# Two blocks on one core: q and k stored by parts, marks on GpSimd, half of the first tile copied from its bank

## The chip, the cores and the metric

The kernel runs on one core of a Trainium2 chip. Its engines go through instruction streams of their own and meet at semaphores: TensorE (PE in the profile; PEld loads its weights), VectorE (DVE), ScalarE (ACT), GpSimd (POOL) and SyncE (SP), which here issues the DMAs. The metric is the device time in us of one execution, taken as the median of several runs.

## The reference

Two attention blocks work on x of 8 sequences, 1024 positions and 256 features, each behind a layer norm and with a residual sum. The first has 16 heads of 64 (4 for keys and values), rotary positions, a causal mask and a top-64 filter on each row of scores. The second has 16 heads of 16 without a mask and normalizes over the queries of a key; two normalizations and a GELU follow.

```python
scores = jnp.where(causal_mask, NEG_INF, einsum(q, k) / sqrt(64))          # first block
threshold = top_k(scores, 64)[0][..., -1:]
scores = jnp.where(scores < threshold, NEG_INF, scores)
x = x + (softmax(scores) @ v) @ Wo.T
...
attn = softmax(einsum('bqd,bkd->bkq', q, k) / sqrt(256))                   # second block
z = einsum('bkq,bkv->bqv', attn, v) @ Wo
x = x + gelu(l2(l2(z) @ Wff))
```

## The kernel before

The loop runs over the 8 sequences. Within one, every engine has its order written out by hand; nothing is planned at run time. A **head** of the first block has 8 tiles of 128 rows; tile i has (i + 1) x 128 columns, 128 to 1024, because of the causal mask.

For the 64th largest value of each row of tiles 1 to 7, VectorE makes a guess from the mean and variance of the scores (`first_guess`); ScalarE counts how many values lie above it (`count`); two corrected guesses follow (`second_guess`, `third_guess`), and the third is counted too. What lies above the third guess, the limit, is then moved out of the way, and VectorE looks through the rest for its 16 largest values (`take_window`: max, replace, max). Their place in order is known from the count, so `choose` picks the 64th. `flags` has TensorE add up in how many rows that went well; where a row failed, `search_again` finds its threshold by eight rounds. Tile 0 needs no guess: `first_tiles` takes the lower half of it (rows 64 to 127) of two heads at once, from the buffer `firsts`, into which `set_aside` copies each head's half out of SBUF (line 997).

How values are moved out of the way: in tile 1, GpSimd compares with the limit and multiplies by -3e38 (`mark_first`, line 884), and adds the scores to that mark (line 887). In tiles 2 to 7, ScalarE computes a steep ramp, Relu(2^27 (x - limit)) (`lift_over`, line 718), and GpSimd subtracts it from the scores (line 894). Limits stand in `limit` (tile 1) and `lift` (tiles 2 to 7), made at the end of `third_guess` (lines 1105 and 1107).

VectorE's stream is the long one. In its step j it has the variances of head j, the windows of head j - 1 in three groups between the guesses of head j, then `choose` (j - 1), `third_guess` (j), which ends in the limit of head j, in some steps the sum of an output (`add_out`, line 1216), the flags, and the tail: for each tile the product of exponentials with "score is at least the threshold" (`probabilities`, line 1190, two inputs in SBUF), the copy of head j + 1's scores out of PSUM with their maxima (`take_scores`, line 990) and their moments (line 1023). In the tail of every second step come `first_tiles`. GpSimd works in the same order: sums of a rotation (`add_ropes`, lines 866 and 872), then the limit's wait and the seven tiles. GpSimd takes a head's tiles after VectorE has searched all tiles of the head before it, since both use the buffer `rest`; VectorE searches tile i once GpSimd has counted up `z_done` for it.

In the **second block** q and k are projected in 4 units of 128 rows (8 heads each; two units of q, two of k). Each number is split into three bfloat16 parts (`a` = 0, 1, 2; lines 1296 and 1298: cast, subtract, cast, subtract), and a score is the sum of eight of the nine products of parts. For that, eight copies of 16 rows lie on top of each other in the partitions, q's parts in the order 0 0 0 1 1 1 2 2 and k's as 0 1 2 0 1 2 0 1. Before, the DMAs write these stacks to DRAM (lines 399 and 402, eight stores of 256 KB for each unit), all splits of one step for all units first, and then two loads for each head bring them back (lines 411 and 412). A chunk has 4 heads; two chunks have buffers. TensorE's tiles (line 613) go key block by key block through the 4 heads of a chunk, so its first four tiles wait for one head's loads each. VectorE takes each tile's maximum (line 1313), ScalarE its exponentials (line 800), and TensorE sums values (line 626).

## Time and profile before

| | |
|---|---|
| median of 3 runs | 9952.11 us (9942.56 to 9954.87) |
| the profiled execution | 9962.16 us, its span 9960.4 us |
| DVE busy | 7548.3 us (76%), 17492 instructions |
| PE busy | 6379.5 us (64%), granted clock 0.786 of full speed in the mean |
| ACT busy | 6028.8 us (61%) |
| POOL busy | 2246.9 us (23%) |
| DMA | 198.41 MB, 20 GB/s in the mean |

The profile is of one execution. Busy time is the time in which an engine had an instruction running; waits for semaphores and DMA issues do not count. The bracket at the end of a timeline row is the idle time in front of it and what ended that.

### The profile page before, as it was taken

Reading aid. Unit: us, or ns where it says so; the run is one execution under the profiler, and the core shown is the slowest. Engines: PE = TensorE matmul, PEld = TensorE weight load, DVE = VectorE, ACT = ScalarE, POOL = GpSimd, SP = SyncE. Lnnn points to the kernel's source line nnn. Section 1 sums busy time; section 2 is a strip of 40 time slices with the busy share of each in tenths; the row PEclk is TensorE's granted clock in tenths of the full one; section 3 lists DMA queues with packets and bytes.
Section 4 is the critical chain, followed back from the end, with each engine's and each line's share of the span. In section 5 each row is a group of like instructions: output and inputs, shape, how many; then the busy total and the mean of one; then the engine's idle time right before and its main releaser. Section 6 shows DMA issues by size and latency. Waiting matters only on the chain. (4 is left out here: it accounts for less than half of the span.)

```text
span 9960.4 us, 118118 instructions
## 1 busy us (share of the span) xinstructions
PE 6379.5 (64%) x30080; PEld 3879.7 (39%) x30080; DVE 7548.3 (76%) x17492; ACT 6028.8 (61%) x11888; POOL 2246.9 (23%) x1615
## 2 busy tenths in 40 slices
PE   5665766566666575566756657566675666666666
PEld 3444244341444423344234442344423444144441
DVE  7886678766788667788758887588776887678876
ACT  4665666556566565556646666465665665656656
POOL 2331033210223102222022320232202331032310
PEclk7787878678778787777877779777787787877778
DMA  0001100001000110000100001000010000100001
GB/s 24 5 5 41 43 4 9 2 36 48 4 5 5 42 41 4 5 5 2 68 17 5 5 2 68 17 5 5 2 68 17 5 6 26 55 6 5 5 20 54
DMA packets 99505, 198.41 MB, mean 20 GB/s; under 512 B 7552, under 2 KB 24320, under 8 KB 98560
## 3 DMA queue, kind: packets, MB, share of 16 engines
q1 hardware_dynamic: 98688, 189.50, 5.4%
q8 instruction: 270, 4.42, 0.2%
q14 instruction: 547, 4.48, 0.1%
HBM read 113.98 MB, written 75.50 MB: 19 GB/s over the span
## 5 line engine op out<-in xcount | busy, mean ns | idle before, releaser
L703 ACT ACTIVATE sign<-big,guess 128x256 bf16<-128x256 f32 (+6 forms) x2688 | 2188.7, 820 | 237.7 <-DVE guess L1052 224.2
L483 PE MATMUL banks<-kT,qT 128*128 128x512 f32 (+3 forms) x3072 | 1527.8, 630 | 895.8 <-DVE big L990 678.6
L516 PE MATMUL banks<-v,probT 128*128 128x64 f32 x9216 | 1322.5, 298 | 629.4 <-ACT probT L730 629.4
L894 POOL TENSOR_TENSOR big<-big 128x384 f32<-128x384 f32 (+5 forms) x768 | 1544.3, 2045 | 340.2 <-ACT big L718 340.2
L516 PEld LDWEIGHTS banks<-v,probT 128*128 128x128 f32 x9216 | 1294.8, 219 | 699.7 <-ACT probT L730 492.9
L1313 DVE TENSOR_REDUCE nmax<-banks 128x1 f32<-128x1024 f32 x1024 | 1216.1, 1215 | 294.5 <-PE banks L613 287.8
L800 ACT ACTIVATE big<-banks,nmax 128x1024 f32<-128x1024 f32 x1024 | 1128.8, 1114 | 232.6 <-PE banks L626 186.5
L483 PEld LDWEIGHTS banks<-kT,qT 128*128 128x128 f32 x3072 | 629.3, 238 | 1524.0 <-DVE big L990 859.9
L730 ACT ACTIVATE probT<-banks 128x512 f32<-128x512 f32 (+3 forms) x1536 | 687.5, 487 | 774.8 <-PE banks L503 773.7
L1190 DVE SCALAR_TENSOR_TENSOR big<-big,thr 128x128 f32<-128x128 f32 (+7 forms) x1024 | 1087.8, 1069 | 84.3 <-ACT big L710 45.0
L443 PE MATMUL banks<-xnT,w 128*128 128x512 f32 x1536 | 823.7, 698 | 422.9 <-DVE big L990 415.4
L747 ACT ACTIVATE spread<-mean_var 128x7 f32<-128x7 f32 x128 | 26.8, 210 | 1709.5 <-DVEq L1039 1709.5
L613 PE MATMUL banks<-big 128*128 128x512 bf16 x2048 | 652.5, 409 | 456.0 <-ACT big L800 236.9
L990 DVE TENSOR_SCALAR_CACHE_REDUCE big<-banks 128x128 f32<-128x128 f32 (+7 forms) x1024 | 768.3, 750 | 120.5 <-PE banks L486 115.5
L503 PE MATMUL banks<-ident,big 128*128 128x128 f32 x4608 | 813.0, 318 | 71.5 <-DVE big L1190 71.5
L884 POOL TENSOR_SCALAR big<-big,limit 128x256 f32<-128x256 f32 x128 | 146.5, 1144 | 2933.2 <-DVE limit L1107 2933.2
L1115 DVE MAX8 window<-big 128x8 f32<-128x256 f32 (+6 forms) x896 | 731.8, 817 | 69.5 <-DVE mean_var L1036 39.1
L1119 DVE MAX8 window<-big 128x8 f32<-128x256 f32 (+6 forms) x896 | 741.9, 828 | 30.9
L1117 DVE MATCH_REPLACE8 big<-window,big 128x256 f32<-128x256 f32 (+6 forms) x896 | 724.9, 809 | 0.0
L503 PEld LDWEIGHTS banks<-ident,big 128*128 128x128 f32 x4608 | 666.1, 179 | 115.0 <-DVE big L1190 90.1
L710 ACT ACTIVATE big<-big,nbias 128x128 f32<-128x128 f32 (+7 forms) x1024 | 696.4, 764 | 1.4
L718 ACT ACTIVATE big<-big,lift 128x384 f32<-128x384 f32 (+5 forms) x768 | 606.6, 871 | 118.1 <-DVE lift L1105 118.1
(128 smaller groups left out, 8138.3 us busy)
## 6 DMA issues: line engine op xcount, KB each, us to landing
q_stack<-big SPq DMA_DIRECT2D x128, 256.0 KB, 2.6
k_stack<-big SPq DMA_DIRECT2D x128, 256.0 KB, 3.0
big<-q_stack SPq DMA_DIRECT2D x128, 256.0 KB
big<-k_stack SPq DMA_DIRECT2D x128, 256.0 KB
w<-in_w SPq DMA_DIRECT2D x32, 832.0 KB, 4.5
x_in<-in_x SPq DMA_DIRECT2D x8, 1024.0 KB, 7.7
wo<-in_wo SPq DMA_DIRECT2D x32, 256.0 KB, 2.7
out<-acc SPq DMA_DIRECT2D x8, 1024.0 KB, 5.4
```

What stands on the lines that cost most here:

```text
L443: last = nc.tensor.matmul(score[s_slot(*use)][:, m * HALF:(m + 1) * HALF], w1[:, c, w:w + P], xnT[:, c, n * HALF:(n + 1) * HALF], start=(c ...
L483: nc.tensor.matmul(score[s_slot(*use)][:, a:e], qT[:, h // 2, i * P:(i + 1) * P], kT[:, h % 2, a:e], start=True, stop=(e < n))
L503: last = nc.tensor.transpose(turn[t_slot(*use)][:, (m % 4) * P:(m % 4 + 1) * P], tile(expo, i)[:, m * P:(m + 1) * P], ident[:, :])
L516: last = nc.tensor.matmul(pv[j % 2][:, i * DH:(i + 1) * DH], probT[:, i % 2, m, :], v1[:, j // GH % 2, m, :], start=(m == 0), stop=(m == i))
L703: nc.scalar.activation(sign[:, n % 2, 0:(i + 1) * P], xs(j, i), ACT.Sign, bias=guess[:, j % 2, m, i:i + 1], accum_out=signs[:, j % 2, m, i ...
L800: nc.scalar.activation(exp2[:, t % EXPS, :], score2[t % RING2][:, :], ACT.Exp, bias=nmax2[:, t:t + 1], accum_out=sum2[:, t:t + 1]).then_in ...
L894: nc.gpsimd.tensor_tensor(tile(rest, i), xs(j, i), tile(rest, i), ALU.subtract).then_inc(z_done, 1)
L990: nc.vector.tensor_scalar(xs(j, i), score[s_slot(*use)][:, 0:(i + 1) * P], 1.0, None, ALU.mult, ALU.max, accum_out=rowmax[:, j % 2, i:i + ...
L1115: nc.vector.max(window[:, i - FIRST, 0:8], r).then_inc(vec_step, 1)
L1119: nc.vector.max(window[:, i - FIRST, 8:16], r).then_inc(topz_done, 1)
L1190: nc.vector.scalar_tensor_tensor(out=tile(expo, i), in0=xs(j, i), scalar=thr[:, j % 2, i:i + 1], in1=tile(expo, i), op0=ALU.is_ge, op1=ALU ...
L1313: nc.vector.tensor_reduce(nmax2[:, t:t + 1], score2[t % RING2][:, :], AX.X, ALU.max, negate=True).then_inc(nmax2_ready, 1)
```

## The change

Three things are changed. In the second block each part is stored once (12 stores of 256 KB in place of 32); the loads repeat it. For each head three groups of copies (3, 3 and 2) are loaded by two DMAs each: one reads one part of q and repeats it, one reads the parts of k one after the other. The units go in the order q0, k0, q1, k1 (`UNITS`), each is split in full before the next, and the loads of chunks 0 and 1, which need the first two units alone, are issued before the last two are stored. The parts of the last two units stand in `rope` and `work`, since the exponentials overwrite the place of the others.

In the first block the marks of GpSimd are made for all of tiles 1 to 7 by the compare and multiply that tile 1 had; `lift_over` goes from ScalarE, the buffer `lift` from VectorE, and with it a test in `choose` that the threshold is above zero. The order of the last operations of `choose` changes too. And the lower half of tile 0 is copied into `firsts` out of its PSUM bank at once after its scores (line 995 after the change), and the copy frees the bank.

```diff
+UNITS = [(u % 2) * (N_RAW // 2) + u // 2 for u in range(N_RAW)]
+PAIR = N_RAW // 2
...
-        parts = big[:, 0:6 * S].bitcast(BF16).rearrange("p (u a s) -> p u a s", a=PARTS, s=S)
+        pieces = [big[:, k * HALF:(k + 1) * HALF].bitcast(BF16) for k in range(PAIR * PARTS)]
+        pieces += [rope[:, k // 2, k % 2, :].bitcast(BF16) for k in range(4)]
+        pieces += [work[:, k * HALF:(k + 1) * HALF].bitcast(BF16) for k in range(2)]
+
+        def part(u, a):
+            return pieces[u * PARTS + a]
...
-                for a in range(PARTS):
-                    for u in range(N_RAW):
-                        sp.wait_ge(split_step, b * (4 * N_RAW) + (SPLIT_AT[a] * N_RAW + u + 1) + ONE)
-                        hold(sp)
-                        rows = slice(u % (N_RAW // 2) * P, (u % (N_RAW // 2) + 1) * P)
-                        if u < N_RAW // 2:
-                            for n in range(PARTS * a, min(PARTS * (a + 1), STACK)):
-                                sp.dma_start(q_stack[n, rows, :], parts[:, u, a, :]).then_inc(parts_stored, 16)
-                        else:
-                            for n in range(a, STACK, PARTS):
-                                sp.dma_start(k_stack[n, rows, :], parts[:, u, a, :]).then_inc(parts_stored, 16)
+                def store_parts(pair):
+                    for u in range(pair * PAIR, (pair + 1) * PAIR):
+                        first = UNITS[u] % (N_RAW // 2) * P
+                        for a in range(PARTS):
+                            sp.wait_ge(split_step, b * (4 * N_RAW) + (4 * u + SPLIT_AT[a] + 1) + ONE)
+                            hold(sp)
+                            dst = q_parts if UNITS[u] < N_RAW // 2 else k_parts
+                            sp.dma_start(dst[a, first:first + P, :], part(u, a)).then_inc(parts_stored, 16)
+
+                def load_chunk(c):
+                    for h in range(CH):
+                        at = (c * CH + h) * DH2
+                        done = head_loaded[c % 2][h]
+                        for n in range(0, STACK, PARTS):
+                            m = min(PARTS, STACK - n)
+                            to = slice(n * DH2, (n + m) * DH2)
+                            sp.dma_start(qst[c % 2][to, h, :],
+                                         q_parts[n // PARTS:n // PARTS + 1, at:at + DH2, :].broadcast_to(
+                                             [m, DH2, S])).then_inc(done, 16)
+                            sp.dma_start(kst[c % 2][to, h, :], k_parts[0:m, at:at + DH2, :]).then_inc(done, 16)
+
+                store_parts(0)
+                sp.wait_ge(parts_stored, b * (16 * STORES) + 8 * STORES)
+                hold(sp)
+                load_chunk(0)
+                load_chunk(1)
+                store_parts(1)
                 sp.wait_ge(parts_stored, (b + 1) * (16 * STORES))
                 hold(sp)
-                for c in range(NCH):
-                    if c >= 2:
-                        sp.wait_ge(filled2, b * (NCH * TILES2) + (c - 1) * TILES2 + ONE)
-                        hold(sp)
-                    for h in range(CH):
-                        at = (c * CH + h) * DH2
-                        sp.dma_start(qst[c % 2][:, h, :], q_stack[:, at:at + DH2, :]).then_inc(head_loaded[c % 2][h], 16)
-                        sp.dma_start(kst[c % 2][:, h, :], k_stack[:, at:at + DH2, :]).then_inc(head_loaded[c % 2][h], 16)
+                for c in range(2, NCH):
+                    sp.wait_ge(filled2, b * (NCH * TILES2) + (c - 1) * TILES2 + ONE)
+                    hold(sp)
+                    load_chunk(c)
...
-                def lift_over(j):
...
-                        nc.scalar.activation(tile(rest, i), xs(j, i), ACT.Relu, bias=lift[:, j % 2, i:i + 1],
-                                             scale=LIFT).then_inc(over_ready, 1)
...
-                def mark_first(j):
-                    nc.gpsimd.tensor_scalar(tile(rest, FIRST), xs(j, FIRST), limit[:, j % 2:j % 2 + 1], REMOVED,
-                                            ALU.is_gt, ALU.mult).then_inc(mark_ready, 1)
-                    pool.wait_ge(mark_ready, per_head(b, j) + 1)
-                    nc.gpsimd.tensor_tensor(tile(rest, FIRST), tile(rest, FIRST), xs(j, FIRST),
-                                            ALU.add).then_inc(z_done, 1)
-
                 def take_off(j, some):
                     for i in some:
-                        n = j * (LATER - 1) + i - FIRST - 1
-                        pool.wait_ge(over_ready, b * (HEADS * (LATER - 1)) + (n + 1))
-                        nc.gpsimd.tensor_tensor(tile(rest, i), xs(j, i), tile(rest, i),
-                                                ALU.subtract).then_inc(z_done, 1)
+                        n = j * LATER + i - FIRST
+                        nc.gpsimd.tensor_scalar(tile(rest, i), xs(j, i), limit[:, j % 2, i:i + 1], REMOVED,
+                                                ALU.is_gt, ALU.mult).then_inc(over_ready, 1)
+                        pool.wait_ge(over_ready, b * (HEADS * LATER) + (n + 1))
+                        nc.gpsimd.tensor_tensor(tile(rest, i), tile(rest, i), xs(j, i),
+                                                ALU.add).then_inc(z_done, 1)
...
+                    op = nc.vector.tensor_scalar(xs(j, i), score[s_slot(*use)][:, 0:(i + 1) * P], 1.0, None, ALU.mult,
+                                                 ALU.max, accum_out=rowmax[:, j % 2, i:i + 1])
+                    if i > 0:
+                        op.then_inc(freed[s_slot(*use)], 1)
+                    else:
+                        nc.vector.tensor_copy(firsts[j % 2 * TOPK:(j % 2 + 1) * TOPK, :],
+                                              score[s_slot(*use)][TOPK:P, 0:P]).then_inc(freed[s_slot(*use)], 1)
 
 
                 def first_tiles(j):
                     w = work[:, 0:P]
-                    dve.wait_ge(vec_step, set_aside(j + 1))
+                    taken(j + 1, 0)
+                    hold(dve)
...
-                    nc.vector.tensor_scalar(lift[:, p, LIFTED], guess[:, p, 2, LIFTED], LIFT, None,
-                                            ALU.mult).then_inc(lift_ready, 1)
-                    nc.vector.tensor_scalar(limit[:, p:p + 1], guess[:, p, 2, LT][:, 0:1], -1.0, None,
+                    nc.vector.tensor_scalar(limit[:, p, LT], guess[:, p, 2, LT], -1.0, None,
                                             ALU.mult).then_inc(limit_ready, 1)
...
-                    step()
-                    dve.wait_ge(vec_step, at)
-                    nc.vector.tensor_reduce(thr[:, p, LT], picked[:, :, :], AX.X, ALU.add).then_inc(vec_step, 1)
-                    dve.wait_ge(vec_step, step())
-                    nc.vector.scalar_tensor_tensor(out=picks[:, LIFTED], in0=thr[:, p, LIFTED], scalar=0.0,
-                                                   in1=picks[:, LIFTED], op0=ALU.is_gt,
-                                                   op1=ALU.mult).then_inc(vec_step, 1)
                     dve.wait_ge(vec_step, step())
                     nc.vector.scalar_tensor_tensor(out=good[:, LT], in0=below[:, LT], scalar=0.0, in1=picks[:, LT],
                                                    op0=ALU.is_lt, op1=ALU.mult).then_inc(vec_step, 1)
                     dve.wait_ge(vec_step, step())
                     nc.vector.tensor_reduce(good[:, 0:1], good[:, LT], AX.X, ALU.add).then_inc(good_ready, 1)
-                    return steps[0]
+                    nc.vector.tensor_reduce(thr[:, p, LT], picked[:, :, :], AX.X, ALU.add).then_inc(vec_step, 1)
+                    return step()
...
-                for m in range(4):
-                    for u in range(N_RAW):
-                        if m == 0:
-                            dve.wait_ge(raw_ready, b * (N_RAW + 2) + (u + 1))
+                for u in range(N_RAW):
+                    dve.wait_ge(raw_ready, b * (N_RAW + 2) + (u + 1))
+                    for m in range(4):
+                        if m > 0:
+                            dve.wait_ge(split_step, b * (4 * N_RAW) + (4 * u + m) + ONE)
+                        if m % 2 == 0:
+                            op = nc.vector.tensor_copy(part(u, m // 2), raw[:, u, :])
                         else:
-                            dve.wait_ge(split_step, b * (4 * N_RAW) + ((m - 1) * N_RAW + u + 1) + ONE)
-                        if m % 2 == 0:
-                            op = nc.vector.tensor_copy(parts[:, u, m // 2, :], raw[:, u, :])
-                        else:
-                            op = nc.vector.tensor_tensor(raw[:, u, :] if m == 1 else parts[:, u, 2, :], raw[:, u, :],
-                                                         parts[:, u, m // 2, :], ALU.subtract)
+                            op = nc.vector.tensor_tensor(raw[:, u, :] if m == 1 else part(u, 2), raw[:, u, :],
+                                                         part(u, m // 2), ALU.subtract)
                         op.then_inc(split_step, 1)
```

On GpSimd, for one head after its limit, there stood before (the mark of tile 1, then one subtraction for each tile with a wait ahead of it):

```order
L904 ISA
L884 TENSOR_SCALAR big<-big,limit 128x256
L887 TENSOR_TENSOR big<-big 128x256
L893 ISA
L894 TENSOR_TENSOR big<-big 128x384
L893 REGISTER_ALU
L894 TENSOR_TENSOR big<-big 128x512
```

and after the change, at the same place:

```order
L905 ISA
L892 TENSOR_SCALAR big<-big,limit 128x256
L894 REGISTER_ALU
L895 TENSOR_TENSOR big<-big 128x256
L892 TENSOR_SCALAR big<-big,limit 128x384
L894 REGISTER_ALU
L895 TENSOR_TENSOR big<-big 128x384
L892 TENSOR_SCALAR big<-big,limit 128x512
L894 REGISTER_ALU
L895 TENSOR_TENSOR big<-big 128x512
```

Every tile now has two operations on GpSimd, and GpSimd waits for itself between them and for no ramp.

On SyncE, between the last stores of the second block and the loads (`big` is the buffer in which splits, q and k lie), there stood before:

```order
L402 DMA k_stack<-big 128x1024 x2
L394 REGISTER_ALU
L402 DMA k_stack<-big 128x1024 x2
L403 REGISTER_ALU
L411 DMA big<-q_stack 128x1x1024
L412 DMA big<-k_stack 128x1x1024
```

and after the change, the loads of the first head:

```order
L402 DMA k_parts<-big 128x1024
L417 ISA
L411 DMA big<-q_parts 48x1x1024
L414 DMA big<-k_parts 48x1x1024
L411 DMA big<-q_parts 48x1x1024
L414 DMA big<-k_parts 48x1x1024
L411 DMA big<-q_parts 32x1x1024
L414 DMA big<-k_parts 32x1x1024
```

Six stores stand ahead of the loads where 32 stood, and a head has six loads in place of two. The other six stores follow behind the 48 loads of two chunks.

On VectorE, the splits of the second block stood one step for all units (from the first casts of the last two units):

```order
L1296 CAST big<-shared 128x1024
L1292 REGISTER_ALU
L1296 CAST big<-shared 128x1024
L1298 TENSOR_TENSOR shared<-shared,big 128x1024 x4
L1296 CAST big<-shared 128x1024 x4
L1298 TENSOR_TENSOR big<-shared,big 128x1024 x4
```

and stand now unit by unit, here the second and the third:

```order
L1282 CAST big<-shared 128x1024
L1284 TENSOR_TENSOR shared<-shared,big 128x1024
L1282 CAST big<-shared 128x1024
L1284 TENSOR_TENSOR big<-shared,big 128x1024
L1277 REGISTER_ALU
L1282 CAST rope<-shared 128x1024
L1284 TENSOR_TENSOR shared<-shared,rope 128x1024
L1282 CAST rope<-shared 128x1024
L1284 TENSOR_TENSOR rope<-shared,rope 128x1024
```

The second unit ends the first pair; the third lies in `rope`.

## Rows read from the trace of the kernel before

**Rows 1.** DVE in a regular head, timeline: start, us, engine, line, operation
```profile
5368.95 0.15 DVE L1107 TENSOR_SCALAR limit<-guess 128x1 f32<-128x1 f32 x1
...
5369.98 0.34 DVE L1190 SCALAR_TENSOR_TENSOR big<-big,thr 128x128 f32<-128x128 f32 x1
...
5371.55 0.28 DVE L990 TENSOR_SCALAR_CACHE_REDUCE big<-banks 128x128 f32<-128x128 f32 x1
...
5382.15 1.88 DVE L1190 SCALAR_TENSOR_TENSOR big<-big,thr 128x1024 f32<-128x1024 f32 x1
...
5390.53 0.43 DVE L1115 MAX8 window<-big 128x8 f32<-128x256 f32 x1 [0.35 <-DVE mean_var L1036]
...
5398.61 2.34 DVE L976 TENSOR_TENSOR rope<-banks,trig 128x1024 f32<-128x1024 f32 x2
...
5409.25 1.21 DVE L1115 MAX8 window<-big 128x8 f32<-128x1024 f32 x1
```

**Rows 2.** POOL in the same head, timeline, waits in brackets
```profile
5369.38 1.14 POOL L884 TENSOR_SCALAR big<-big,limit 128x256 f32<-128x256 f32 x1 [14.29 <-DVE limit L1107]
...
5370.60 0.73 POOL L887 TENSOR_TENSOR big<-big 128x256 f32<-128x256 f32 x1
...
5373.00 13.22 POOL L894 TENSOR_TENSOR big<-big 128x384 f32<-128x384 f32 x6 [1.67 <-ACT big L718]
```

**Rows 3.** DVE in the last head of a sequence, timeline
```profile
5937.59 0.15 DVE L1107 TENSOR_SCALAR limit<-guess 128x1 f32<-128x1 f32 x1
...
5960.02 1.21 DVE L1115 MAX8 window<-big 128x8 f32<-128x1024 f32 x1
...
5967.94 0.34 DVE L1190 SCALAR_TENSOR_TENSOR big<-big,thr 128x128 f32<-128x128 f32 x1
...
5973.32 1.28 DVE L1190 SCALAR_TENSOR_TENSOR big<-big,thr 128x1024 f32<-128x1024 f32 x1
```

**Rows 4.** groups by line: busy us, mean ns, idle before, releasers
```profile
L1190 DVE SCALAR_TENSOR_TENSOR big<-big,thr 128x128 f32<-128x128 f32 (+7 forms) x1024 | 1087.8, 1069 | 84.3 <-ACT big L710 45.0 <-issue 35.5 <-DVEq L1185 3.5
...
L997 DVE COPY firsts<-big 64x128 f32<-64x128 f32 x128 | 162.7, 1271 | 4.0
...
L1145 DVE SCALAR_TENSOR_TENSOR picks<-thr,picks 128x6 f32<-128x6 f32 x128 | 21.2, 166 | 4.5
...
L747 ACT ACTIVATE spread<-mean_var 128x7 f32<-128x7 f32 x128 | 26.8, 210 | 1709.5 <-DVEq L1039 1709.5
```

**Rows 5.** DVE around the first head of a sequence, timeline
```profile
5109.00 0.22 DVE L997 COPY firsts<-big 64x128 f32<-64x128 f32 x1
...
5116.65 0.15 DVE L1107 TENSOR_SCALAR limit<-guess 128x1 f32<-128x1 f32 x1
...
5119.20 0.43 DVE L1115 MAX8 window<-big 128x8 f32<-128x256 f32 x1 [1.85 <-POOL big L887]
...
5127.43 1.42 DVE L1045 TENSOR_TENSOR offset<-spread,search 128x7 f32<-128x7 f32 x1 [6.82 <-ACT spread L747]
...
5149.63 0.15 DVE L1107 TENSOR_SCALAR limit<-guess 128x1 f32<-128x1 f32 x1
```

**Rows 6.** ACT after the first head's limit, timeline
```profile
5116.86 4.75 ACT L718 ACTIVATE big<-big,lift 128x384 f32<-128x384 f32 x6 [13.88 <-DVE lift L1105]
```

**Rows 7.** POOL after the first head's limit, timeline
```profile
5119.00 9.83 POOL L894 TENSOR_TENSOR big<-big 128x384 f32<-128x384 f32 x6
```

**Rows 8.** DVE at the start of the second block, timeline
```profile
4772.17 0.69 DVE L1296 CAST big<-shared 128x1024 bf16<-128x1024 f32 x1 [7.65 <-ACT shared L773]
```

**Rows 9.** SP's DMA queue at the start of the second block, timeline
```profile
4798.52 2.58 SPq L402 DMA_DIRECT2D k_stack<-big  x4
...
4803.56 0.64 SPq L411 DMA_DIRECT2D big<-q_stack  x1
```

**Rows 10.** PE at the start of the second block, timeline
```profile
4809.51 1.03 PE L613 MATMUL banks<-big 128*128 128x512 bf16 x2 [21.22 <-DMA big<-k_stack]
...
4817.28 2.74 PE L613 MATMUL banks<-big 128*128 128x512 bf16 x6 [1.54 <-DMA big<-k_stack]
```

37 lines of the change are left out of this document (8 added, 29 removed).

## The prediction

> **What bounds the kernel now.** I read the table of busy shares first, where VectorE leads, then one head of the first block in time on VectorE and on GpSimd side by side, then the two heads at the ends of the loop, and last the start of the second block. In a regular head (limit at 5368.95, last window search at 5409.25) VectorE goes from one operation to the next, with gaps under 0.4 us in the rows shown [rows 1]. Only one wait in such a head is long, and it is ScalarE's: its square root sat idle 1709.5 us in all for VectorE's variances [rows 4]. So ScalarE's six ramps per head (4.75 us, [rows 6]) are free in all heads but one, and taking them away is worth nothing there. What counts is what VectorE loses, and it loses to GpSimd. With GpSimd adding, the 1024-wide product of line 1190 took 1.88 us [rows 1, 2]; with GpSimd still, 1.28 us [rows 3]. The copy of line 997 took 1.27 us in the mean [rows 4] and 0.22 us with GpSimd still [rows 5]. A two-input VectorE operation, or one that reads and writes SBUF alone, stands behind a GpSimd addition until that ends. The window searches do not: the 256-wide one took 0.43 us with GpSimd still [rows 1] and beside its additions [rows 5, 7].
>
> **Beside GpSimd's compare-multiply ("mark") the product is not held.** The 128-wide product began 0.6 us into a mark that ran 1.14 us [rows 1, 2] and took 0.34 us, as with GpSimd still [rows 3]. The forecast rests on this: the change replaces ramps by marks, and so doubles GpSimd's work but not the part that holds VectorE. The Trainium skill, "SBUF — State Buffer" (SBUF: two separate sides), says that a GpSimd operation and a VectorE operation with two SBUF inputs take one port pair as an exclusive lock for the whole instruction; the trace agrees for additions and not for this mark. By that rule the sum would end on the other side, by the first rival below.
>
> **GpSimd's new chain.** A mark of 256 columns costs 1.14 us, its addition 0.73 us, with 0.08 us between them [rows 2]; the six wider additions take 9.83 us with nothing in their way [rows 7]. They have 4224 columns, so beyond 6 x 0.73 there are 5.45 us for 2688 columns, 2.03 ns each, and 0.21 us of fixed cost. For the wider marks there is no row. From below: each extra column costs what it costs an addition, 7 x 1.14 + 5.45 = 13.4 us for the seven. From above: in proportion to columns, 1.14 x 4480 / 256 = 20.0 us. I take an addition's fixed cost and the rest in proportion: 0.21 us + 3.63 ns a column, 17.7 us. The seven tiles are then ready 2.4, 5.1, 8.5, 12.6, 17.4, 23.0 and 29.3 us after the limit (0.43 us to the start [rows 1, 2]), the last between 25 and 32. Before, a head's additions ended 17.3 us after it [rows 2].
>
 The 4.5 ns per column of the one row lie far off it, unless nearly all of the 1.14 us is fixed.
>
> In a regular head the last window search comes 40.3 us after the limit, and 21.6 us the first [rows 1]. Both move some 3.5 us forward (below), so the last is due at 36.8, and at about 33.3 in the four heads of a sequence without a rotation (its 2.34 us go, [rows 1], and the wait for the rope additions behind it). 29.3 us, and some 2 us of additions held up by products, is in time. I price the remaining waits at 8 us over the run.
>
> **The sum, over 8 sequences of 16 heads.**
> - Products (line 1190): the mean of 1.07 us times eight is 8.55 us a head [rows 4]; the eight of the last head, free, add up to 6.50 us [first and last of them in rows 3]. That is 2.05 us of standing behind additions. After the change they fall, from 1 to 13 us after the limit, among marks and the additions of the narrow tiles: two or three meet one, 0.7 us in all; in the three heads in which the output sum comes first they fall 10 us later, among wider ones, 2.5 us. Mean 1.1, saved 0.95 x 128 = 122 us (bounds 40 and 200).
> - The copy of the first tile's half reads PSUM, which GpSimd's additions do not hold: line 990 reads 128 columns there in 0.28 us beside them [rows 1]. 1.27 becomes 0.28; the bank is released 0.2 us later, and TensorE's third tile with it. 0.8 x 128 = 102 us.
> - Two small VectorE operations go (lines 1145 and 1105), 0.17 us each by the row of one [rows 4], nearly 0.3 us with their waits: 38 us.
> - Against it, what ran while GpSimd was still now meets it: the small operations of the first guess and, where there is no rotation, of the second. A single hit costs up to 1.3 us (line 1045, 1.42 us in head 0 [rows 5] where others of its kind take 0.17, [rows 4]), and GpSimd adds in 10.6 of 29.3 us. Two groups at some 0.45 us, 14 heads: +101 us. At the best, nothing; if small one-input operations also stand behind marks, of up to 4 us, +220.
> - Head 0. Its windows follow the limit at once, and the next limit comes 33.0 us later [rows 5]. Here the ramps do cost: ScalarE counts after 4.75 us of them [rows 6], and VectorE waits 6.82 us for its square root [rows 5]. That wait falls to some 2 us, but GpSimd's last tile is late: ready at 29.3, searched in 3.6, then 3.4 us to the next limit, 36.4. +3.4 x 8 = 27 us (by the bounds -3 to +50).
> - Head 15. No scores follow, so the last search is due 22.4 us after the limit [rows 3], and GpSimd, held up by products, delivers at 30.5: +8.1 x 8 = 65 us (32 to 90).
> - Second block. Now all 16 splits come first; the first of 16 loads is issued at 4803.56, and the fourth tile, the last that waits for a load, starts at 4817.28 [rows 9, 10]. After: the first split is where it was, 4772.17 [rows 8], a unit takes two casts of 0.69 us [rows 8] and two subtractions, 1.28 us each by the free 1024-wide product [rows 3], and the first pair is split at 4780.0. One store of 0.65 us and the 2.5 us from the last store's issue to the first load [rows 9] give 4783.2. For the first chunk there are now 24 loads, not 8; at the 0.62 us of one issue (0.64 and the gap, [rows 9]) that is 14.9 us, and the first tile came 4.7 us behind its second load's issue (two issues after 4803.56, [rows 9, 10]): 4802.8, so 14.5 us earlier, x 8 = 116 us. TensorE, done with the values projection near 4788, and VectorE, done splitting near 4788, are both free then. From below: the pace of the four tiles, 7.77 us for three heads [rows 10], is 1.3 us for each big load; if a small one costs as much, 24 take 31 us and nothing is won. From above: an issue in proportion to rows, a third, 195 us.
>
> -122 - 102 - 38 + 101 + 8 + 27 + 65 - 116 = -177. The profiled run took 9962.16 us around its span, so 9785; it stands 10 us above the median of the runs, and the forecast for a median is 9775 us. With its own bounds not all met on one side it lies between 9660 and 9900.
>
> **Rivals.**
> - Marks hold VectorE too, at line 1190 above all. GpSimd is then in the way without a gap for 30 us, and each product waits for the operation in progress: by the tile times above 0.6, 0.3, 1.2, 0.6, 1.3, 0.2, 1.4, 0.2, together 5.8 us, 3.7 more than now; the two guesses wait for half a mark or addition each, 2.7 us more than now; the copy still gains 0.8. 5.6 x 14 = 78 us a sequence, 11 more in the end heads, less 19 of the second block and the small operations: +70 x 8, about 10520. Against it: 0.34 us in both rows, of one shape at one phase of a mark. 0.09. (It is what the skill's rule above would do here.)
> - Marks are dearer, and GpSimd becomes the bound at line 1115, 1024 wide. Each us after 29.3 costs the two end heads, after 31 the four without a rotation too, after 35 eight more. Without the end heads' 11 us a sequence the forecast has 34 us to lose; they are gone when the last tile comes 5 us later, at 34.3, with marks of 22.7 us, 5.1 ns a column, more than in proportion. From there it is slower; two us later still it ends near 10145. For it: GpSimd alternates compare and add without a rest for the first time. 0.09.
> - The tail of a head does not shrink, because TensorE's scores take over: the clock is at its lower level when they start, and the slots are two. Then only the second block and the small operations are left against the ends and collisions: 9952 - 116 - 38 + 101 + 8 + 92, 9999, or with no collisions 9898; 9950 between them, no change. Against it: the products and half copies that are to shrink are VectorE's own time, and between 5369.98 and 5390.53 no row shown starts behind TensorE [rows 1]. 0.10.
> - Loads no earlier (three times the issues for the same bytes): 9775 + 116 = 9890. 0.10.
> - Marks nearly as cheap as their fixed part, and no collisions: head 0 gains 4, head 15 loses nothing, 9775 - 101 - 27 - 65 - 30 = 9550. 0.08.
>
> **How the numbers follow.** The forecast has 0.54. A measurement of this kernel tells 0.2%, 20 us, from no change. Faster: forecast 0.54, late loads 0.10, cheap marks 0.08, a fifth of the third rival: 0.74. Slower: both first rivals and a third of the third: 0.21. The same: 0.05. The range reaches from towards the cheap-marks case into the dear-marks one, 9620 to 10080; the lock case and the extreme of cheap marks are left out.
>
> **What would show it.** Right: the 1024 product near 1.3 us in most heads; the copy under 0.35 us; marks of about 3.9 us at 1024; GpSimd's last addition ending 29 to 33 us after the limit, before the search that waits for it, except in heads 0 and 15; the first tile of the second block some 20 us after the first split's start, the fourth near 31 us. Wrong: products of 2 us and more beside marks; waits of VectorE at line 1115 for GpSimd in regular heads; loads spaced over 0.7 us; a longer stretch at the lower TensorE clock in the windows' part of a head, which this sum does not hold.

## The result, and the profile after

The changed kernel takes 9878.02 us in the median of five runs (9845.57 to 9895.16), the kernel before 9952.11 us (9940.75 to 9963.58): a ratio of 0.9919, with a 95% interval of 0.9899 to 0.9940. It is faster by some 74 us. The forecast was 9775 us, 177 us faster; the direction was right, the size was not: some four tenths of the saving came. The time still lies inside both of the forecast's ranges, near the upper end of the narrower one (9660 to 9900).

The page after, its head and the groups that the change touches (columns as in [rows 4]):

```profile
span 9876.2 us, 118182 instructions
PE 6392.2 (65%) x30080; PEld 3911.4 (40%) x30080; DVE 7470.1 (76%) x17236; ACT 5431.8 (55%) x11120; POOL 4248.2 (43%) x2383
...
L892 POOL TENSOR_SCALAR big<-big,limit 128x256 f32<-128x256 f32 (+6 forms) x896 | 2362.0, 2636 | 2164.4 <-DVE limit L1103 2164.4
...
L754 ACT ACTIVATE spread<-mean_var 128x7 f32<-128x7 f32 x128 | 26.6, 208 | 1967.1 <-DVEq L1037 1967.1
...
L1180 DVE SCALAR_TENSOR_TENSOR big<-big,thr 128x128 f32<-128x128 f32 (+7 forms) x1024 | 983.2, 967 | 90.9 <-ACT big L725 47.8
...
L1111 DVE MAX8 window<-big 128x8 f32<-128x256 f32 (+6 forms) x896 | 732.6, 818 | 174.6 <-POOL big L895 124.9
```

GpSimd's busy time has nearly doubled, ScalarE's fell by 597 us, and ScalarE only waits longer for VectorE (1967.1 us at its square root, 1709.5 in [rows 4]): that fits the forecast's view that its ramps were free. VectorE's products fell from 1087.8 to 983.2 us, and it now waits 124.9 us for GpSimd at the window searches.

**Where the time went.** The two profiled runs differ by 84 us. I cut both into stretches from limit to limit and added them up over the eight sequences: heads 1 to 14 (from the limit of 1 to that of 15) take 158 us less, the first head 20 more, the stretch from the last head's limit to the first cast of q and k 65 more, and the second block, from that cast to the last reduction, only 3 us less where the forecast had 116. What is left, 8 us less, lies before a sequence's first limit and behind its last reduction.

The second block shows why. TensorE in it (start, duration, line; what ended the wait before it in brackets), where VectorE's first split starts at 4721.82:

```profile
4742.32 1.03 PE L628 MATMUL banks<-big 128*128 128x512 bf16 x2 [4.39 <-DMA big<-k_parts]
4750.45 1.03 PE L628 MATMUL banks<-big 128*128 128x512 bf16 x2 [7.09 <-DMA big<-k_parts]
4758.17 1.03 PE L628 MATMUL banks<-big 128*128 128x512 bf16 x2 [6.69 <-DMA big<-k_parts]
4765.99 2.74 PE L628 MATMUL banks<-big 128*128 128x512 bf16 x6 [6.79 <-DMA big<-k_parts]
```

The first tile comes 20.5 us after the first split, as forecast (some 20; 37.3 before, [rows 8, 10]). The fourth comes 44.2 us after it, not 31; before it was 45.1 [rows 8, 10]. One head's loads arrive every 7.8 us, as three heads' did before. The queue of SP in the same stretch, when it issues the loads:

```profile
4731.82 0.77 SPq L411 DMA_DIRECT2D big<-q_parts  x1
4732.63 0.69 SPq L414 DMA_DIRECT2D big<-k_parts  x1
...
4739.81 0.63 SPq L414 DMA_DIRECT2D big<-k_parts  x1
...
4744.72 2.21 SPq L411 DMA_DIRECT2D big<-q_parts  x1
4746.97 1.29 SPq L414 DMA_DIRECT2D big<-k_parts  x1
4748.30 1.31 SPq L411 DMA_DIRECT2D big<-q_parts  x1
```

The first twelve issues are 0.72 us apart, near the 0.62 that the forecast took; then they slow to the pace at which the loads are carried, some 1.3 us each (4740.50 to 4754.61 for the next twelve). The view by stretches says what carries them (columns: stretch, its length, busy time and instructions of PE, PEld, DVE, ACT and POOL, clock, DMA share, GB/s). Before, in the middle of the loads:

```profile
4812.00:4822.00 10.00, 5.84 (x12) 1.13 (x12) 6.08 (x7) 7.19 (x12) 0.00 (x0) 0.50 0.53 203
```

And after:

```profile
4735.00:4751.00 16.00, 4.52 (x18) 2.51 (x16) 3.46 (x4) 4.05 (x5) 0.00 (x0) 0.66 0.19 73
```

A DMA share of 0.53 is eight and a half of 16 engines at work, 0.19 is three. In both traces one row of 2 KB takes some 80 ns. A load before had eight parts of 16 rows; a load now has three (or two) parts of 16 rows. Sixteen rows of 80 ns one behind the other are 1.28 us in either case: the small load costs as much as the big one if each part goes to one engine. Runs 1 to 3 test that.

### The profile page after: what moved, and what is told of

It is laid out like the page before. It is cut to its first block and busy times, and to the rows that moved or that the text cites. A ratio compares the mean times of both kernels' runs of the same rounds, so it can differ in the third digit from the quotient of the medians.

```text
span 9876.2 us, 118182 instructions
## 1 busy us (share of the span) xinstructions
PE 6392.2 (65%) x30080; PEld 3911.4 (40%) x30080; DVE 7470.1 (76%) x17236; ACT 5431.8 (55%) x11120; POOL 4248.2 (43%) x2383
## 5 line engine op out<-in xcount | busy, mean ns | idle before, releaser
L892 POOL TENSOR_SCALAR big<-big,limit 128x256 f32<-128x256 f32 (+6 forms) x896 | 2362.0, 2636 | 2164.4 <-DVE limit L1103 2164.4
L498 PE MATMUL banks<-kT,qT 128*128 128x512 f32 (+3 forms) x3072 | 1494.4, 618 | 902.9 <-DVE firsts L995 553.0
L531 PE MATMUL banks<-v,probT 128*128 128x64 f32 x9216 | 1379.7, 307 | 705.5 <-ACT probT L737 705.5
L531 PEld LDWEIGHTS banks<-v,probT 128*128 128x128 f32 x9216 | 1358.3, 228 | 774.7 <-ACT probT L737 528.6
L895 POOL TENSOR_TENSOR big<-big 128x256 f32<-128x256 f32 (+6 forms) x896 | 1444.8, 1613 | 74.7
L754 ACT ACTIVATE spread<-mean_var 128x7 f32<-128x7 f32 x128 | 26.6, 208 | 1967.1 <-DVEq L1037 1967.1
L1180 DVE SCALAR_TENSOR_TENSOR big<-big,thr 128x128 f32<-128x128 f32 (+7 forms) x1024 | 983.2, 967 | 90.9 <-ACT big L725 47.8
L915 POOL TENSOR_TENSOR vscaled<-big,rinv 128x64 f32<-128x64 f32 x256 | 75.2, 294 | 2078.6 <-DVE rinv L1294 2078.6
L518 PE MATMUL banks<-ident,big 128*128 128x128 f32 x4608 | 861.0, 331 | 68.5 <-DVE big L1180 68.5
L1111 DVE MAX8 window<-big 128x8 f32<-128x256 f32 (+6 forms) x896 | 732.6, 818 | 174.6 <-POOL big L895 124.9
L518 PEld LDWEIGHTS banks<-ident,big 128*128 128x128 f32 x4608 | 709.3, 189 | 112.1 <-DVE big L1180 88.5
```

The lines of the kernel that those rows point to most:

```text
L498: nc.tensor.matmul(score[s_slot(*use)][:, a:e], qT[:, h // 2, i * P:(i + 1) * P], kT[:, h % 2, a:e], start=True, stop=(e < n))
L518: last = nc.tensor.transpose(turn[t_slot(*use)][:, (m % 4) * P:(m % 4 + 1) * P], tile(expo, i)[:, m * P:(m + 1) * P], ident[:, :])
L531: last = nc.tensor.matmul(pv[j % 2][:, i * DH:(i + 1) * DH], probT[:, i % 2, m, :], v1[:, j // GH % 2, m, :], start=(m == 0), stop=(m == i))
L892: nc.gpsimd.tensor_scalar(tile(rest, i), xs(j, i), limit[:, j % 2, i:i + 1], REMOVED, ALU.is_gt, ALU.mult).then_inc(over_ready, 1)
L895: nc.gpsimd.tensor_tensor(tile(rest, i), tile(rest, i), xs(j, i), ALU.add).then_inc(z_done, 1)
L1180: nc.vector.scalar_tensor_tensor(out=tile(expo, i), in0=xs(j, i), scalar=thr[:, j % 2, i:i + 1], in1=tile(expo, i), op0=ALU.is_ge, op1=ALU ...
```

## Experiments

The edits are shown shortened, with loops and names written out where that is shorter.

**1. The changed kernel with 16-row loads.** What if the rows, not the parts, are the outermost dimension of a load?

```diff
-  for h in range(CH):                      # 6 loads a head: 3, 3, 2 parts of q and of k
-      sp.dma_start(qst[c % 2][to, h, :], q_parts[a:a+1, at:at+DH2, :].broadcast_to([m, DH2, S]))
-      sp.dma_start(kst[c % 2][to, h, :], k_parts[0:m, at:at+DH2, :])
+  for n in range(STACK):                   # 16 loads a chunk: 16 rows by four heads
+      to = slice(n * DH2, (n + 1) * DH2)
+      sp.dma_start(qst[c % 2][to, :, :], q_parts[n // PARTS, rows, :].rearrange("(h d) s -> d h s", d=DH2))
+      sp.dma_start(kst[c % 2][to, :, :], k_parts[n % PARTS, rows, :].rearrange("(h d) s -> d h s", d=DH2))
```

> The changed kernel, with each chunk's q and k loaded in 16 loads of 16 rows by four heads (128 KB each) instead of 24 loads of 48 or 32 rows. In the changed kernel three DMA engines at a time carry a load, 16 rows of 80 ns each, 1.28 us a load whatever its size. Theory A, a load's rows are dealt to the engines by the outermost dimension of its pattern (3 parts before, 16 rows now): 4 rows an engine, 0.32 us a load, so the issues (some 0.7 us each) set the pace; first tile near 25 us after the first cast of q and k, fourth near 30 instead of 46.4; 13 to 14 us less in each sequence, about 9770 us. Rival B, every load costs 1.28 us whatever its shape: last load near 34 us, first tile 34, fourth 38, about 9815 us. Rival C, something other than the loads holds the first chunk (values cast, reductions): no change, about 9878 us.

Measured: 9844.81 us median, but between 9765.35 and 9865.97 (ratio to before 0.9915, 0.9894 to 0.9935), so the total hardly tells. The trace does. The two quick executions, the profiled one among them (9774.58), lie at theory A's number. All 16 engines work (the share of 1.07 is as the view gives it):

```profile
4716.00:4732.00 16.00, 3.67 (x18) 2.88 (x16) 2.98 (x3) 2.05 (x2) 0.00 (x0) 0.68 1.07 120
```

The issues are short, 0.47 us apart, as theory A said. Yet only 120 GB/s come through: a row now takes 302 ns in the median instead of 80. The expectations of runs 1 to 3 count a tile to the end of its maximum on VectorE, 22.9 and 46.5 us after the first cast for the first and the fourth tile of the changed kernel (means of the eight sequences). Here they end after 31.8 and 36.6 us, which is nearer to rival B's numbers than to A's; the first is late also because every load now holds rows of all four heads, so TensorE waits for the whole chunk. B's reason, a fixed price of 1.28 us a load, is not what the view shows. What is new is that all engines write into the same 16 neighbouring partitions, which run 3 tests. Rival C falls: by its stretches the second block takes 85 us less than in the changed kernel.

**2. The changed kernel with k stored head by head**, so that the same load of k is one run of 48 rows; q's loads are untouched.

```diff
-  k_parts = nc.dram_tensor("k_parts", (PARTS, D, S), ...)
+  k_parts = nc.dram_tensor("k_parts", (H2, PARTS * DH2, S), ...)
-  sp.dma_start(kst[c % 2][to, h, :], k_parts[0:m, at:at + DH2, :])
+  sp.dma_start(kst[c % 2][to, h, :], k_parts[c * CH + h, 0:m * DH2, :])
```

> The changed kernel with the parts of k stored head by head, so that a load of k reads 48 (or 32) rows that follow one another; loads, their number, bytes and order stay, and q's are untouched. Theory A, outermost dimension: k's loads spread over 16 engines, 2 or 3 rows each, 0.24 us, q's stay at 1.28 us on three engines; the 24 loads of a chunk take some 16 us instead of 31, fourth tile near 32 us instead of 46.4, about 9775 us. Rival B, a fixed price a load: no change, about 9878 us. Rival D, the repeated reading of the same rows (q's broadcast) is what is slow and k's part is not: no change either, and the rows of the DMA show k's loads no shorter.

Measured: 9817.69 us (ratio 0.9878, 0.9859 to 0.9898). The same number of loads, of the same bytes in the same order, and the fourth tile ends 37.2 us after the first cast instead of 46.5. In the middle of the loads:

```profile
4714.00:4730.00 16.00, 3.09 (x6) 0.39 (x6) 3.50 (x3) 4.14 (x6) 0.00 (x0) 0.55 0.39 127
```

Twice the engines are at work (0.39 against 0.19), and 127 GB/s come instead of 73. A fixed price a load (B) and the repeated reading (D) both said no change; both fall. The size that theory A gave is missed: it had the fourth tile near 32 us and 9775 us in all. One head's loads come every 4.7 us, of which q's three, one behind the other at 1.28 us, make 3.8. In the profiled executions the second block gains 82 us over the changed kernel, and the first block loses 26 of them again (heads 1 to 14 and the last); I did not look for the reason.

**3. The changed kernel with 16-row loads onto every eighth partition.** The stacks' rows are interleaved (row d x 8 + n instead of n x 16 + d, which the product over rows does not notice).

```diff
-  to = slice(n * DH2, (n + 1) * DH2)
-  sp.dma_start(qst[c % 2][to, :, :], ...)
+  sp.dma_start(qst[c % 2][n::STACK, :, :], ...)
```

> The changed kernel with 16 loads a chunk of 16 rows by four heads, as in the run with 16-row loads, but the rows of the stacks interleaved, so that a load's 16 rows land on every eighth SBUF partition and not on 16 neighbours. In that run 16 engines worked at a time, yet a row took 302 ns instead of 80 ns. Theory A2, 16 engines writing into one group of 16 neighbouring partitions get in each other's way: spread out, a row takes 80 to 100 ns again, the issues (0.47 us each) set the pace, first tile near 22 us after the first cast and fourth near 27 instead of 46.4; some 19 us a sequence, 9710 to 9740 us. Rival B2, the read side (rows of four heads far apart) or the size of the load is what takes time: rows stay near 300 ns, first tile near 32, fourth near 37, as with neighbouring rows (profiled 9775, median 9845 us).

Measured: 9734.33 us (ratio 0.9793, 0.9769 to 0.9817), inside theory A2's 9710 to 9740. The same loads now bring 206 GB/s instead of 120:

```profile
4678.00:4690.00 12.00, 4.92 (x21) 3.45 (x21) 3.56 (x4) 2.05 (x2) 0.00 (x0) 0.74 0.69 206
```

The first tile ends 25.3 us and the fourth 30.2 us after the first cast, and the median row takes 84 ns again. The only edit against run 1 is where the rows land, so it was the 16 neighbouring partitions that held the engines up there. Now the issues set the pace, as theory A2 said, but 0.64 us apart and not 0.47: 128 KB every 0.64 us are 205 GB/s. By its stretches the second block takes 139 us less than that of the kernel before.

**4. The kernel before with the new second block alone.**

```diff
-  for a in range(PARTS): ...               # 32 stores of 3 or 2 copies, then loads of 8 parts
+  store_parts(0); load_chunk(0); load_chunk(1); store_parts(1)   # as in the change, with UNITS and the splits by unit
```

> The kernel before with the second block of the changed one alone (parts stored once, small loads, pairs). Theory A: the first tile comes 16 us earlier and the fourth no earlier than before, so within 15 us of the kernel before (about 9945 us). Rival: the new loads are fine and it is the changed first block (GpSimd's late end of the last head) that pushes the second block back; then this kernel gains the 116 us of the forecast, or at least 60 (9840 to 9890 us).

Measured: 9928.3 us over 12 runs (ratio 0.9992, 0.9979 to 1.0006): nothing. The fourth tile starts 43.9 us after the first cast, 45.5 in the kernel before (means of the eight sequences). The rival, that the new first block spoils a good second one, falls.

**5. The kernel before with the copy from the bank alone.**

```diff
-  dve.wait_ge(vec_step, set_aside(j + 1))          # tensor_copy(firsts, xs(j, 0)[TOPK:P, :])
+  nc.vector.tensor_copy(firsts[...], score[s_slot(*use)][TOPK:P, 0:P])   # right behind line 990
```

> The kernel before with the copy of the first tile's half taken from the bank alone (ramps on ScalarE and old second block stay). The copy falls from 1.27 to 0.29 us, 125 us of VectorE's time over the run. Theory: VectorE is the bound in most heads, so 80 to 125 us come off, 9830 to 9870 us, and the marks of the changed kernel were worth nothing on balance. Rival: ScalarE's ramps, or operations that now meet GpSimd's additions, take it back: 20 to 50 us, 9900 to 9930 us.

Measured: 9715.63 us (ratio 0.9773, 0.9755 to 0.9790), 224 us faster, beyond both theories and three times what the whole change brought. The copy is as short as forecast (the group by line):

```profile
L995 DVE COPY firsts<-banks 64x128 f32<-64x128 f32 x128 | 37.6, 293 | 1.8
```

VectorE's busy time falls by 133 us, nearly all of it here. Two things come on top. First, the mean of 1.27 us [rows 4] hides two kinds of head: the copy took 0.22 us behind the limits of heads 1, 6, 10 and 14 and at a sequence's ends, and 1.98 or 2.24 us in 70 of the 80 other places, so that the heads that can gain gain more than the mean: undisturbed, 52.2 us became 50.1 and 47.6 became 45.5. Second, there are 50 stretches between an odd head's limit and the next without an output sum or a search again (the short heads). 20 of them took some 53 us before, with TensorE's clock granted at 1.2 GHz for longer in the windows' part (a mean share of 0.65 from 20 us after the limit on, 0.81 in the other short heads), and 8 do now, at 50.8. That is some 65 us. Why TensorE falls to the lower level less often, I did not find out. The edit also moves the copy to an earlier place; what the place and what the bank alone gave was not told apart.

**6. The kernel before with the marks alone** (old copy, old second block).

```diff
-  nc.scalar.activation(tile(rest, i), xs(j, i), ACT.Relu, bias=lift[:, j % 2, i:i + 1], scale=LIFT)
-  nc.gpsimd.tensor_tensor(tile(rest, i), xs(j, i), tile(rest, i), ALU.subtract)
+  nc.gpsimd.tensor_scalar(tile(rest, i), xs(j, i), limit[:, j % 2, i:i + 1], REMOVED, ALU.is_gt, ALU.mult)
+  nc.gpsimd.tensor_tensor(tile(rest, i), tile(rest, i), xs(j, i), ALU.add)
```

> The kernel before with the marks on GpSimd alone (all seven tiles, the two small VectorE operations gone); the copy still reads SBUF and the second block is the old one. The forecast's terms for this part make +41 us (products -122, small operations -38, collisions +101, last tile's waits +8, first head +27, last head +65): about 9985 us. Theory M, by the rows of the changed kernel: products -103, small operations -43, collisions +174, end heads +85: +113 us, about 10055 us. Rival N, parts add up exactly (changed kernel -74, copy alone -224, second block alone about 0): +150 us, about 10090 us. Rival O, the marks pay here as they free ScalarE: below 9930 us.

Measured: 10020.46 us (ratio 1.0083, 1.0062 to 1.0104): 79 us slower. The median lies between the forecast's 9985 and theory M's 10055, rival N is 70 us off, and rival O falls. The profiled execution is the quickest of the six (9997.9) and only 36 us over the one of before. By its stretches the first head costs 20 us and the last 56 more, while heads 1 to 14 gain 32, though 28 of the 50 short heads are now long ones, 8 more than before at over 5 us each. The marks also relieve the old copy:

```profile
L977 DVE COPY firsts<-big 64x128 f32<-64x128 f32 x128 | 91.0, 711 | 4.0
```

91.0 us against 162.7 [rows 4]. So the parts do not add up: marks +79, copy -224, second block 0 make -145, and the change as a whole made -74. The difference is 71 us, and the copy's row would account for it: the 72 us by which the marks shorten the old copy are there once, not twice. That this is the whole reason is not shown, since the heads at the lower clock also change from run to run (20 before, 8 with the copy, 28 with the marks).

**7. Copy from the bank and the second block with the loads of run 3, ramps kept, no marks.**

Against the kernel before, the copy is that of run 5, and the second block is that of run 4 with the 16 loads a chunk of run 3.

> The kernel before with the copy from the bank, and the new second block with the interleaved 16-row loads; ScalarE's ramps stay, no marks. Theory: copy -224 and some 19 us a sequence of the second block, -150: 9560 to 9580 us, the fastest of all. Rival: the second block's gain needs the first block's marks (ScalarE free earlier) or is used up behind the last head: about 9715 us, as the copy alone.

Measured: 9567.0 us (ratio 0.9624, 0.9602 to 0.9646), as expected. With the changed kernel's marks (run 3) it is 9734.33: beside a copy from the bank the marks cost 167 us.

**8 and 9. GpSimd's additions begin later.** Kernel 7 with one more wait ahead of the three widest additions, and ahead of all six behind the ramps.

```diff
   for i in some:
+      if i == ST - 3 and j >= 1:          # run 9: i == FIRST + 1
+          pool.wait_ge(prob_ready, per_tile(b, j - 1, ST - 1) + 1)
+          hold(pool)
       pool.wait_ge(over_ready, ...)
```

> The fastest kernel so far (copy from the bank, interleaved 16-row loads, ramps kept) with one wait more on GpSimd: the three widest additions of a head begin only when VectorE's last product of that head is done. Theory K, what VectorE loses to GpSimd is set by which additions lie beside which operations: the products' 1172 us fall by 100 to 180, the small operations (line of nbias, the first guess) gain 60 to 110 by standing behind the moved additions; 30 to 80 us off, 9490 to 9540 us. Rival L, every addition holds VectorE for as long wherever it lies, as each finds some two-input operation: no change, 9567 us within 15.

> The same with all six additions behind the ramps held until the last product. Theory K: the products fall by 200 to 250 us to near their free 6.5 us a head, but nbias and the first guess stand behind an addition in nearly every head (1 to 1.5 us of 14 heads in 16, 110 to 170 us) and the windows of the next tiles come close to the additions; 9480 to 9600 us. Rival L: 9567 us within 15.

Measured: 9479.84 us for three (ratio 0.9528, 0.9511 to 0.9544), the fastest kernel of all, and 9885.02 us for six (0.9948, 0.9927 to 0.9968). The groups of the products and of nbias in kernel 7:

```profile
L1203 DVE SCALAR_TENSOR_TENSOR big<-big,thr 128x128 f32<-128x128 f32 (+7 forms) x1024 | 1084.1, 1066 | 86.5 <-ACT big L725 51.4 <-issue 29.4 <-DVEq L1198 3.5
...
L1044 DVE TENSOR_SCALAR nbias<-rowmax 128x8 f32<-128x8 f32 x128 | 19.5, 152 | 0.0
```

With three additions held back:

```profile
L1206 DVE SCALAR_TENSOR_TENSOR big<-big,thr 128x128 f32<-128x128 f32 (+7 forms) x1024 | 934.1, 919 | 96.7 <-ACT big L725 50.5 <-issue 40.9 <-DVEq L1201 3.5
L1047 DVE TENSOR_SCALAR nbias<-rowmax 128x8 f32<-128x8 f32 x128 | 72.5, 566 | 0.0
```

And with six:

```profile
L1206 DVE SCALAR_TENSOR_TENSOR big<-big,thr 128x128 f32<-128x128 f32 (+7 forms) x1024 | 837.9, 825 | 96.7 <-ACT big L725 53.0 <-issue 38.5 <-DVEq L1201 3.5
L1047 DVE TENSOR_SCALAR nbias<-rowmax 128x8 f32<-128x8 f32 x128 | 121.5, 949 | 0.0
L1061 DVE TENSOR_TENSOR offset<-spread,search 128x7 f32<-128x7 f32 x128 | 112.3, 877 | 57.1 <-ACT spread L762 57.1
```

Theory K's mechanism holds for three: products lose 150 us, nbias gains 53 (the first guess nothing), and 87 us come off, somewhat more than its 30 to 80. (The 1172 us that it gives for the products are not what kernel 7's row has, 1084.1.) Six free the products nearly wholly (837.9 us; eight free ones a head make 832), but nbias and the first guess gain 307 us over kernel 7, where theory K had 110 to 170, and VectorE's waits for ScalarE's counts, which follow the guesses, rise from 221 to 427 us. Of that second price theory K had nothing, and its 9480 to 9600 missed. Rival L falls by either run.

## Why the prediction was wrong, by its steps

**Second block: the step that failed.** Of 116 us, 3 came, and that is the miss: heads 1 to 14 and the two ends came out within 7 us of their sums. The working was right up to the first load's issue (10.0 us behind the first split's start, forecast 11.0) and the first tile (20.5, forecast some 20). The term that was mis-sized is the price of a small load: 0.62 us, the time of an issue, for 24 loads, when it is 1.3 us, the time in which they are carried. The prediction had this value: it is its own lower bound ("if a small one costs as much, 24 take 31 us and nothing is won"), and its rival "loads no earlier" at 9890 us, with a chance of 0.10, is what happened, though not for the reason in its brackets: the 24 issues are quick (0.72 us at first), the carrying is not. It had also named loads spaced over 0.7 us as a sign of being wrong. An issue tells how fast the queue takes work, not how fast the work is done. The view by stretches of the kernel before would have been a hint: at a share of 0.53 only some eight engines carried the big loads, as many as these have parts, and the new loads have three. Runs 1 to 3 show that this is the cause and that the 116 us were there to be had: with better loads the changed kernel stands at 0.9793 of the kernel before instead of 0.9919, some 125 us more, and its second block takes 139 us less than that of the kernel before. The Trainium skill, "DMA: Bandwidth & Descriptors" (Why a DMA increments its semaphore by 16 and not by 1), has the rule: the number of engines is the largest up to 16 that divides the slowest dimension of both sides. The trace agrees: a share of 0.53 for eight parts is 8.5 engines, 0.19 for three is 3, and with 16 rows all 16 work.

**Heads 1 to 14: a right sum of wrong terms.** Forecast -153 us, measured -158. Over the whole run the copy gave 125 us of busy time, not 102; the products 105 [rows 4], not 122; the two small operations 43, not 38 (two of 0.17 us in each of 128 heads are 43 without their waits); and the collisions took 173, not 101. That leaves 100 us of VectorE's time. In heads 1 to 14 alone VectorE's operations take 112 us less, and the other 46 are shorter waits. The clock moved too, both ways: of the 50 short heads 10 ran long (51.5 us in the mean where the others take 46) instead of 20, but 8 of the even heads took some 57 us instead of 51, which none did before (granted share 0.69 against 0.78 from 20 us after the limit on). The forecast had named a longer stretch at the lower clock as a sign of being wrong, but its sum held nothing of it; that the sum came out is chance.

One reading behind the copy's term was wrong too. The 128-column row of line 990 at 5371.55 [rows 1] does not lie beside an addition: GpSimd was still from 5371.33 to 5373.00 [rows 2]. What was drawn from it holds all the same: in run 5, 29 of the 128 copies lie beside an addition, and all take 0.29 us.

The collisions as the trace shows them, GpSimd first in a regular head (limit at 5299.66):

```profile
5302.05 1.74 POOL L892 TENSOR_SCALAR big<-big,limit 128x384 f32<-128x384 f32 x1
5303.87 1.52 POOL L895 TENSOR_TENSOR big<-big 128x384 f32<-128x384 f32 x1
5305.38 1.99 POOL L892 TENSOR_SCALAR big<-big,limit 128x512 f32<-128x512 f32 x1
5307.45 1.28 POOL L895 TENSOR_TENSOR big<-big 128x512 f32<-128x512 f32 x1
...
5317.33 1.81 POOL L895 TENSOR_TENSOR big<-big 128x768 f32<-128x768 f32 x1
...
5328.33 2.36 POOL L895 TENSOR_TENSOR big<-big 128x1024 f32<-128x1024 f32 x1
```

And VectorE in the same head:

```profile
5302.58 0.29 DVE L995 COPY firsts<-banks 64x128 f32<-64x128 f32 x1
5302.80 0.60 DVE L1180 SCALAR_TENSOR_TENSOR big<-big,thr 128x384 f32<-128x384 f32 x1
...
5305.41 1.32 DVE L1180 SCALAR_TENSOR_TENSOR big<-big,thr 128x640 f32<-128x640 f32 x1
...
5307.61 1.93 DVE L1180 SCALAR_TENSOR_TENSOR big<-big,thr 128x768 f32<-128x768 f32 x1
...
5317.61 1.56 DVE L1029 TENSOR_SCALAR nbias<-rowmax 128x8 f32<-128x8 f32 x1
```

In the last head, with GpSimd still, the same products take (VectorE):

```profile
5904.80 0.61 DVE L1180 SCALAR_TENSOR_TENSOR big<-big,thr 128x384 f32<-128x384 f32 x1
...
5906.02 0.89 DVE L1180 SCALAR_TENSOR_TENSOR big<-big,thr 128x640 f32<-128x640 f32 x1
5906.82 1.02 DVE L1180 SCALAR_TENSOR_TENSOR big<-big,thr 128x768 f32<-128x768 f32 x1
```

The 768-wide product starts inside an addition and ends 0.8 us behind it; nbias, eight columns wide, takes 1.56 us and ends with the 768-wide addition. The 384-wide product lies wholly beside a mark and is free; the 640-wide one starts with a mark and loses 0.43. The forecast counted two groups of small operations but not nbias, which alone took 53 of the 173 us, nor the rope's additions, which now come right behind the last mark, beside the second guess (76 us more for its first and third operation, most of it beside them).

**First rival, the lock.** It falls: of 385 products that lay wholly beside a mark, 332 were as short as free ones. The other 53 lost 0.24 to 0.63 us, so "not held" is not quite true either, and the marks grow beside products too: 1024 columns take 3.70 us in 107 heads and 4.4 to 4.7 in 21. The Trainium skill, "SBUF — State Buffer" (SBUF: two separate sides), says that the port pair is locked for the whole instruction and the loser waits it out; the additions agree (the 768-wide product takes 1.93 us beside one and 1.02 free), the marks do so only in part.

**The chain on GpSimd and the ends of the loop were right.** The marks of a head take 18.5 us (forecast 17.7), the last tile is ready 28.6 us after the limit in the first head and 28.6 to 31.4 in the others, 30.8 in the last (forecast 29.3, and 30.5 in the last). In heads 1 to 14 the last search comes behind it: nearly all of the 124.9 us at the window searches are waited in the first heads (66) and the last heads (58). In the first head, VectorE at the last search and the next limit, and what it waited for:

```profile
5063.98 0.17 DVE L1103 TENSOR_SCALAR limit<-guess 128x7 f32<-128x7 f32 x1
...
5092.77 1.23 DVE L1111 MAX8 window<-big 128x8 f32<-128x1024 f32 x1 [2.70 <-POOL big L895]
...
5099.53 0.17 DVE L1103 TENSOR_SCALAR limit<-guess 128x7 f32<-128x7 f32 x1
```

From limit to limit 35.55 us (forecast 36.4, before 33.0 [rows 5]): +20 us over the run for a forecast +27. The last head ends 65 us later over the run, forecast +65.

**What the forecast did not see at all** is how unlike the parts are. It had the copy at -102, the marks with all their terms at +41 and the second block at -116. Alone they make -224, +79 and 0. Two of the three were off by 100 us or more, in opposite directions.

## What to carry to other kernels

Price a transfer by what carries it, not by its issue: count the engines that its outermost dimension can feed, read the DMA share beside the bytes, and spread its rows over the partitions. Where two engines hold each other up, moving work in time can pay: one wait took 150 us off the products and put 53 us on a small operation; with all six additions held back (run 9) the kernel lost 318 us. And a mean over 128 copies is not the price of the copy that a head waits for.

## What the runs showed of the hardware

- One 2 KB row takes some 80 ns on one DMA engine (84 in the median). Sixteen engines that write into 16 neighbouring SBUF partitions slow to 302 ns a row and 120 GB/s in all; onto every eighth partition the same loads reach 206 GB/s. The Trainium skill, "SBUF — State Buffer" (Door 1: The DMA port swizzle), counts the ports that a range of partitions reaches, 27.2 GB/s each. By its formula, an estimate, 16 neighbours reach four ports, 109 GB/s, and every eighth partition eight, 218 GB/s. Against the first stand the measured 120, and the measurement decides. The second no run here shows: the 206 are the pace of the issues, and the engines' share was 0.69.
- SP's issue of a load is not one price: 0.47 us apart with 16 rows onto neighbours, 0.64 onto every eighth partition, 0.72 with three parts (the first twelve).
- A GpSimd compare-multiply takes 1.14 us for 256 columns and 3.70 for 1024: 3.3 ns a column and 0.3 us, where its addition takes 2.1 ns a column (0.73 and 2.34 us).
- VectorE's copy out of a bank takes 0.29 us whether GpSimd adds or not (run 5: 29 copies beside an addition, 99 with GpSimd still); out of SBUF 0.22 to 2.25.
